# Token norm's variance sums issued beside layer 1's second pair of banks, now on the off-diagonal tiles

### What is the reference?

```python
# token mixer
a = einsum(x, W1) + b1
for _ in range(8):
    up   = relu(a + shift_r(up)   @ W2.T + b2)
    down = relu(a + shift_l(down) @ W2.T + b2)
h = relu(c + shift_r(up) @ W4.T + b4 + shift_l(down) @ W4.T + b4)

# token norm, then attention (scan over positions), then its own norm
y = (h - mean(h)) / sqrt(var(h) + 1e-5)
q, k, v, gates = y @ Wq + bq, (y @ Wk + bk) / 8, y @ Wv + bv, y @ Wg + bg
h = h + rmsnorm(gated_scan(q, k, v, gates)) * norm_scale

# a second layer norm, then experts weighted by a softmax
h = h + experts(layernorm(h))
```

### What does the change do?

In full turns the two variance sums of the token norm leave their place behind layer 1. They are issued inside layer 1, one ahead of bank 3's sum and one ahead of bank 2's; bank 2 of layer 1 lies on the off-diagonal tiles in every turn with `late`, so that banks 2 and 3 are both there. Turns that aren't full keep the old order. `layer` now takes the special path wherever `beside` is given, and layer 3 gives it under the same condition as before. Nothing moves on the other engines.

```diff
         SWAPPED = {(k, late): (1, 3) for k in range(1, 8) for late in (False, True)}
-        SWAPPED[3, True] = (1, 2, 3)
+        SWAPPED[1, True] = SWAPPED[3, True] = (1, 2, 3)
...
             def layer(it, k, buf, late, beside=None):
 
                 for p in range(2):
-                    if p == 1 and late and k == 3:
+                    if p == 1 and beside:
                         for h, j in enumerate((3, 2)):
                             beside(h)
                             bank_sum(it, k, j, late)
...
-                if mix:
-                    layer(it, 1, buf, late)
-                if att:
-                    for h in range(2):
-                        pe.wait_ge(s["sq_out"], 2 * a + h + 1)
-                        if not plain:
-                            after(pe, s["hr_out"], 2 * a + h - 1)
-                        same_half(QB[2 + h], mean_mat, SQ[:, hs(h)], s["var_mm"])
+                def variance(h):
+                    pe.wait_ge(s["sq_out"], 2 * a + h + 1)
+                    if not plain:
+                        after(pe, s["hr_out"], 2 * a + h - 1)
+                    same_half(QB[2 + h], mean_mat, SQ[:, hs(h)], s["var_mm"])
+
+                if mix:
+                    layer(it, 1, buf, late, variance if full else None)
+                if att and not full:
+                    for h in range(2):
+                        variance(h)
...
                 if mix:
-                    layer(it, 3, buf, late, rms)
+                    layer(it, 3, buf, late, rms if late else None)
```

### What did one profiled run look like?

The page is one execution under the profiler, slowest core; times in us unless marked ns, Lnnn a source line. Parts: engine busy times, 40 slices in busy tenths (PEclk is TensorE's granted clock), DMA queues, the critical chain, the costliest instruction groups (busy, mean ns, idle before and its releaser), DMA issues.

```text
span 542.1 us, 11823 instructions
## 1 busy us (share of the span) xinstructions
PE 513.6 (95%) x4698; PEld 242.6 (45%) x4698; DVE 420.2 (78%) x711; ACT 370.6 (68%) x663; POOL 143.1 (26%) x156
## 2 busy tenths in 40 slices
PE   5999999999999999999999998989899999999994
PEld 4534455544554554554554543344333333333331
DVE  6438989958968968978978968994478888866674
ACT  1668779769869869869869869865545555455550
POOL 9400111140150150150160161240123132332120
PEclk9999999999999999999999999998999999999998
DMA  3440000000000000000000000000002122121212
GB/s 71 92 101 2 1 23 1 2 23 2 1 23 2 1 23 2 1 24 2 1 2 1 1 2 1 1 2 1 1 2 40 26 34 39 22 40 21 40 21 44
DMA packets 41145, 10.03 MB, mean 19 GB/s; under 512 B 39669, under 2 KB 39837, under 8 KB 41085
## 3 DMA queue, kind: packets, MB, share of 16 engines
q1 hardware_dynamic: 39941, 8.32, 8.5%
q0 software_dynamic: 768, 0.69, 0.6%
q10 hardware_dynamic: 376, 0.21, 0.2%
HBM read 4.62 MB, written 4.59 MB: 17 GB/s over the span
## 4 chain that ended last, share of the span: by engine, by line
PE 58%; DVE 31%; issue 5%; ACT 4%; DMA 1%; ACTq 0%; DVEq 0%
PE QB L1297 10%; PE TB L1041 9%; PE TB L880 8%; PE TB L1049 5%; DVE AT L1440 5%; PE QB L1049 4%; DVE M L1622 3%; PE QB L958 3%; DVE U L1409 3%; PE QB L931 2%; PE TB L958 2%; PE TB L862 2%; PE QB L951 2%; ACT LF_UT L687 2%; DVE V L1681 2%
## 5 line engine op out<-in xcount | busy, mean ns | idle before, releaser
L880 PE MATMUL TB<-U,w2T 64*64 64x512 f32 x896 | 148.4, 599 | 0.5 <-ACT U L564 0.5
L564 ACT ACTIVATE U<-TB 128x512 f32<-128x512 f32 x176 | 96.2, 601 | 33.9 <-PE TB L862 33.5
L804 ACT ACTIVATE E<-TB,bn_t 128x512 f32<-128x512 f32 x106 | 67.1, 684 | 63.3 <-PE TB L1041 63.3
L862 PE MATMUL TB<-X,w_in 42*64 42x512 bf16 x512 | 75.8, 382 | 4.5 <-DMA X<-x_parts_by_row 3.0
L1041 PE MATMUL TB<-XN,fw 64*64 64x512 f32 x512 | 70.7, 599 | 1.5 <-ACT E L572 1.5
L880 PEld LDWEIGHTS TB<-U,w2T 64*64 64x64 f32 x896 | 52.0, 134 | 39.1 <-issue 14.2
L1409 DVE TENSOR_SCALAR U<-TB 128x512 f32<-128x512 f32 x80 | 52.4, 684 | 15.1 <-PE TB L862 15.1
L931 PE MATMUL QB<-XC_IS,wproj 64*64 64x512 f32 x384 | 60.3, 598 | 1.5 <-ACT LI L696 1.0
L1297 PE MATMUL QB<-E,fwo 64*64 64x512 f32 x216 | 56.0, 590 | 0.8 <-DVE E L1753 0.8
L1297 PE MATMUL QB<-E,fwo_sw 64*64 64x512 f32 x216 | 55.2, 590 | 0.0
L497 POOL TENSOR_TENSOR IK<-NN,M 128x512 f32<-128x512 f32 x16 | 20.1, 1275 | 120.2 <-DVE NN L1673 120.2
(11 more groups left out here) (260 smaller groups left out, 960.4 us busy)
## 6 DMA issues: line engine op xcount, KB each, us to landing
result<-V SPq DMA_DIRECT2D x64, 64.0 KB, 1.8
X<-x_parts_by_row SPq DMA_DIRECT2D x45, 48.0 KB
XN<-in_ffn_v SPq DMA_DIRECT2D x2, 256.0 KB, 4.8
XN<-in_ffn_g SPq DMA_DIRECT2D x2, 256.0 KB, 8.2
x_parts_by_row<-XN SPq DMA_DIRECT2D x3, 112.0 KB, 2.8
fw<-in_ffn_W POOLq DMA_DIRECT2D x2, 128.0 KB, 3.8
XN<-in_x SPq DMA_DIRECT2D x1, 224.0 KB, 2.8
X<-x_parts_by_row ACTq DMA_DIRECT2D x3, 48.0 KB
```

What stands on the lines that cost most here:

```text
L564: nc.scalar.activation(U3[:, 2 * j:2 * j + 2, 1:T + 1], rowsof(TB[j][:, :]), ACT.Relu)\
L804: nc.scalar.activation(H1[(N_AHEAD + i) % 2][:, k, :], TB[k][:, :], ACT.Relu, bias=bn_t[:, 0, p:p + 1]).then_inc(b["h1"], 1)
L862: mm = pe.matmul(TB[j][half[out_half], :], w_in[D * r:D * r + KA, 0, :], XB[D * r:D * r + KA, buf, 512 * j:512 * j + 512], start=(k == 0), ...
L880: pe.matmul(TB[j][half[r ^ (j in SWAPPED[k, late])], :], w2T[half[r], D * r:D * r + D], U3[half[r], 2 * j:2 * j + 2, 2 * down:2 * down + T ...
```

### How long did it take before?

| | before |
|---|---|
| median of 3 timed runs | 548.57 us (545.21 to 549.11) |
| the profiled execution, its time | 543.99 us |
| span of its trace | 542.1 us |
| TensorE matmul busy | 513.6 us (95%) |
| VectorE busy | 420.2 us (78%) |
| ScalarE busy | 370.6 us (68%) |
| chain that ended last | TensorE 58%, VectorE 31%, issue 5%, ScalarE 4% |

### Did it help?

The edit cost 0.87% of the run time.

Over 11 runs of each, the kernel took 545.21 us before (542.04 to 549.11) and 550.52 us after (548.46 to 552.69). The ratio is estimated at 1.0087, with a 95% interval of 1.0061 to 1.0113: slower by 3.3 to 6.2 us. (The two medians alone would give 1.0097, which lies inside it.) The profiled executions have spans of 542.1 and 548.0 us.

A forecast was written before the change was run, and what follows sets the result against it. The prediction took TensorE (95% busy) to bound full turns, with the norm's chain around layer 1 just as late. A 1.3 us delay less 0.3 made good, 1.0 us in six turns, gave 554.5 us, range 548.5 to 559.5.

The forecast's parts named there:

- the saved tile time: Layer 1, variance sums moved off the fullest (diagonal) tiles: saves at most about 0.65 us in a turn, not regained in layer 2.
- The first step: Layer 1, ScalarE: bank 2's relu, started at about 201.5, now starts near 203.05, behind the late second pair.
- The last step: Later in the turn: 0.3 us of the 1.3 us delay made good, since chains not hanging on the norm keep their time.
- Six equal turns: Full turns: a loss of 1.0 us in each of six, 6 us.
- The other side: Later turns: slack in the norm's chain, only tile time counts; six times 0.65 us won, 544.7 us; no separate chance given.

### Why it got slower, and what the prediction had right and wrong

**The main cause.** The change put the second pair of layer 1 (banks 2 and 3) behind ScalarE's squares in TensorE's order and put both of its banks on the same tiles, and bank 2's result is what ScalarE relus ahead of the norm's logarithms. So the normed product, for which the projections already waited, came 0.93 us later in a turn (1.23 us of idle time ahead of their weight load instead of 0.48), and a full turn went from 40.70 to 41.64 us. The runs divide it: with the squares taken sooner on ScalarE the turn fell to 41.07 us, so 0.57 us were the wait for the squares; the same exchange in the kernel before moved nothing. The other 0.37 us is what the layout cost by itself in the kernel before, where the sums of banks 2 and 3 follow each other on the off-diagonal tiles. Without the new layout the new place of the sums would have been worse: with bank 2 left on the diagonal tiles a turn took 42.49 us. What is lost reaches the projections through ScalarE: with one logarithm taken ahead of bank 2's relu the turn fell by 0.49 us, though bank 2 was as late as ever, and with the squares sooner as well it fell to 40.59 us, though bank 2's relu was still 0.83 us later than before the change.

**The direction and the chain: right.** The prediction said that a chain of squares, sums, logarithm, exponential and product binds the turn beside a TensorE at 95%, and that the saved tile time wouldn't come back in layer 2. In the changed kernel TensorE came to its last weight load of layer 2 0.18 us later than before. Even with the squares and one logarithm moved forward on ScalarE, a turn was only 0.11 us shorter than before the change, of the 0.65 us of tile time that the prediction had put at most. The Trainium skill, "Perfetto Trace Analysis", section "Identifying the Most-Contended Engine", says that TensorE's busy share is no good measure of how near it is to its limit. These traces fit that: 513.6 us busy before and 513.9 after, with 5.9 us between the spans, so the busy time didn't tell the loss either.

**The size of a turn: right by errors that cancel, which is luck.** The prediction had bank 2's relu moved by 1.55 us (from about 201.5 to 203.05), the second logarithm by 1.3 us after its idle time of 0.20 us had taken up a part, and 0.3 us of that made good later in the turn: a loss of 1.0 us. The first step was near: the relu moved by 1.39, since TensorE began the second pair 0.05 us after the first square ended and not about 0.25 us. Then the prediction let the chain take up too little: from the relu to the second logarithm 0.46 us went, not 0.2. The logarithms had started 0.80 us apart, with a wait for the second variance sum between them, and now run back to back behind the relu, each starting 0.48 us after the one before although it takes 0.60. So the closed gap took up the idle 0.20 us and the overlap of 0.12 us as well, 0.32 us in all, and another 0.14 us went between the relu and the first logarithm. The second logarithm and the product moved by 0.93 us only. The last step failed: nothing was made good later, for from the first square to the product a turn lost 0.95 us, in all 0.94.

**Six equal turns: not quite.** The first full turn lost 1.64 us instead of 0.94, because VectorE folds weights there between the relu of bank 3 and the product, so the delay came through bank 3's relu, 1.64 us late, without the slack of the logarithms. The prediction looked at one turn and multiplied.

**The total: inside the range, smaller than forecast.** The forecast was 6 us, or 1.1%, to 554.5 us, with the larger chance on slower by over 1%; measured were 0.87% (0.61 to 1.13) and 550.52 us. The six turns by the traces make 1.64 + 5 x 0.94 = 6.3 us; the changed kernel's profiled execution reached the product of the first turn with attention 0.57 us sooner (39.81 against 40.38; this moment lies anywhere from 38.54 to 40.81 in the traces of the eight kernels), and so its span is only 5.9 us longer. Most of the distance between 554.5 and 550.52 isn't in the effect: the forecast added 6 us to a median of three runs, 548.57, and eleven runs of the same kernel have their median at 545.21.

**The other side, refuted.** The case for faster was that later turns have slack in the norm's chain and only tile time counts, 544.7 us. In the traces the turns behind the first full one are alike to 0.02 us in length, and each had the wait for the product.

### What carries over to other kernels?

Before work is put into a free tile or slot of an engine that stops at each wait in its order, compare when its input is ready with when the work behind it starts now: here the work behind the slot had started at 199.90 and the first square came at 200.6, and everything behind it waited. Follow the delayed result to the next engine and see what stands behind it in that engine's order; a relu whose lateness cost nothing through its own layer held up two logarithms that were on the critical chain. When such a slot is wanted all the same, move the producer first: exchanging two pairs of squares, free by itself, was worth 0.57 us of the 0.94 that a turn had lost.

### What did the runs show of the hardware?

Matmuls of different tiles don't always start in the order of the program. In the kernel with the new layout alone, the first variance matmuls started beside the sums of banks 2 and 3 and ahead of the inputs that precede them in the program:

```profile
202.28 0.65 PE L958 MATMUL QB<-SQ,mean_mat 64*64 64x512 f32 x2
202.69 0.59 PE L880 MATMUL TB<-U,w2T 64*64 64x512 f32 x2
202.75 0.60 PE L958 MATMUL QB<-SQ,mean_mat 64*64 64x512 f32 x2
203.12 0.38 PE L862 MATMUL TB<-X,w_in 42*64 42x512 bf16 x2
```

The Trainium skill, "TensorE: Matmul & The Clock Gate", section "Part 3: Packing small matmuls — row/col tiling", says that a weight load is pulled ahead of matmuls in flight where it targets other rows of the array or the background weight buffer. This trace shows such loads, without telling which of the two lets them through: the variance sums' weights were loaded at 202.27 beside off-diagonal sums that ran from 201.40 to 202.85. The section also says that matmuls start and end strictly in program order. With tiles of 64x64 this trace differs: a variance matmul of 202.28 started 0.84 us ahead of an input matmul of 203.12 that stands before it. The measurement decides here. So the order of the program wasn't kept between tiles. A wait is another matter: in the changed kernel the sum of bank 3 stood behind the wait for the squares and started at 203.67, right with the variance sum, though the relu of bank 3 had ended at 202.56. In this place nothing went ahead of an open wait, whatever its tile.
